# Exponents over two banks and values of two steps together in the last group of a cross-attention, and maxima in pairs in its projections

### Which function is being tuned?

```python
k = ctx @ kw.T + kb            # 6272 x 128, also v
logits_1 = q1 . k1 * SCALING   # per head 64 x 6272
logits_2 = q2 . k2 * SCALING
a1, a2 = softmax(logits_1), softmax(logits_2)
x = x + ((a1 - lam * a2) @ v * (1 - LAMBDA_INIT)) @ out_proj_weight.T + out_proj_bias
x = x + self_attention(layernorm(x))      # tail
x = x + mixture_of_experts(layernorm(x))  # tail
```

### Which lines change?

In the last group an exponent instruction reads two neighbouring banks (1024 columns), and the six banks 0 to 5 serve as three pairs in turn; the small product for the position bias goes to bank 6, behind step 1. The value products of two steps follow every second step. One product of saved sums moves from a middle group to the last. In `ORDER` units 2 to 13 of the maxima stand in pairs behind two units of keys or values.

```diff
--- before.py
+++ after.py
@@ -56,24 +56,28 @@
 KBUF = 3
 
 CAUGHT_UP = 2
-BIAS_AT = 4
-SUMS_AT_ROW = (1, 2, 3, 4, 5, 6)
-SUMS_AT = (11,)
+BIAS_AT = 1
+SUMS_AT_ROW = (2, 3, 4, 5, 6)
+SUMS_AT = (5, 9)
 UNITS_AT = ((1, 1, 1, 1, 1, 1, 2, 1, 1, 2, 1, 1), (1,) * 12, (0,) * 12)
-VALUES_AT = ((0, 0, 0, 0, 2, 2, 1, 1, 1, 1, 1, 0), (2, 0, 1, 1, 1, 1, 1, 1, 1, 1, 1, 0), (2, 0, 1, 1, 1, 1, 1, 1, 1, 1, 1, 0))
+VALUES_AT = ((0, 0, 0, 0, 2, 2, 1, 1, 1, 1, 1, 0), (2, 0, 1, 1, 1, 1, 1, 1, 1, 1, 1, 0),
+             (0, 2, 0, 2, 0, 2, 0, 2, 0, 2, 0, 2))
 SPLIT1 = 4 * CK
 SECOND_AT = 5
 PER_SLOT = 2 * PAIRS + 1
 LAST_E = PER_SLOT * GROUPS - 1
 
+LAST_SLOT = LAST_E + 1 - 2 * PAIRS
 RING_BANK = []
 for e in range(LAST_E + 1):
-    RING_BANK.append(min((4, 5, 6) if e <= PER_SLOT * (GROUPS - 1) else (4, 5, 6, 2, 3),
-                         key=lambda b: max([n for n in range(e) if RING_BANK[n] == b], default=b - 8)))
+    if e < LAST_SLOT:
+        RING_BANK.append(min((4, 5, 6), key=lambda b: max([n for n in range(e) if RING_BANK[n] == b], default=b - 8)))
+    else:
+        RING_BANK.append((e - LAST_SLOT) % 6)
 
 ORDER = [(x.rstrip("0123456789"), int(x.lstrip("kvmqx") or 0)) for x in (
-    "k0 k1 x k2 q0 k3 q1 k4 k5 k6 m0 k7 m1 k8 v0 m2 k9 m3 k10 v1 m4 k11 m5 k12 v2 m6 k13 m7 v3 "
-    "m8 v4 m9 v5 m10 v6 m11 v7 m12 v8 m13 v9 m14 m15").split()]
+    "k0 k1 x k2 q0 k3 q1 k4 k5 k6 m0 k7 m1 k8 v0 k9 m2 m3 k10 v1 k11 m4 m5 k12 v2 k13 m6 m7 v3 v4 "
+    "m8 m9 v5 v6 m10 m11 v7 v8 m12 m13 v9 m14 m15").split()]
 UNITS = [x for x in ORDER if x[0] in "kv"]
 FIRST_PASS1 = sum(1 for x in ORDER[:ORDER.index(("m", 1))] if x[0] in "kv")
 UNIT_BANK = []
@@ -885,6 +889,16 @@
                 act.wait_ge(ring_full, row_entry(g) + 1)
                 nc.scalar.copy(qmax[:, g % 2, :], bank(RING_BANK[row_entry(g)])[:, 0:COLS]).then_inc(ring_read, 1)
 
+            def wide_exponents(g, p):
+                q = PAIRS * g + p
+                n = len(tiles_of(p))
+                e = entry(g, p, 1)
+                b = RING_BANK[e] - 1
+                src = p1[:, b // 2, :, 0:n * COLS] if b < 4 else ring[:, b - 4:b - 2, 0:n * COLS]
+                act.wait_ge(ring_full, e + 1)
+                nc.scalar.activation(probs[:, q % PROBS, :, 0:n, :], src.rearrange("p s (i n) -> p s i n", n=COLS),
+                                     ACT.Exp, scale=SUB ** -0.5 / MSCALE).then_inc(ring_read, 2)
+
             def exponents(g, p):
                 q = PAIRS * g + p
                 n = len(tiles_of(p))
@@ -905,7 +919,7 @@
                 for p in range(PAIRS):
                     if p == PAIRS - 1 and g < GROUPS - 1:
                         max_row(g + 1)
-                    exponents(g, p)
+                    (wide_exponents if g == GROUPS - 1 else exponents)(g, p)
                     if g == 0 and p < len(LATE_V):
                         t0, nt = LATE_V[p]
                         act.wait_ge(unit_full, len(UNITS) + p + 1)
@@ -1003,7 +1017,7 @@
             nc.vector.memset(coef[0:T, :], 1.0 - LAMBDA_INIT).then_inc(coef_done, 1)
             nc.vector.tensor_tensor(xbo[:, :], a_("x")[0:T, :], b_("bo", T), ALU.add).then_inc(xbo_done, 1)
             dve.wait_ge(rel_ps, 1)
-            nc.vector.tensor_copy(relT[:, :], bank(1)[0:H, 0:2 * T - 1]).then_inc(rel_sb, 1)
+            nc.vector.tensor_copy(relT[:, :], bank(6)[0:H, 0:2 * T - 1]).then_inc(rel_sb, 1)
             dve.wait_ge(lam_e, 1)
             nc.vector.tensor_tensor(lamx[:, :], lame[:, 1:2], lame[:, 0:1], ALU.subtract).then_inc(lam_s, 1)
             dve.wait_ge(lam_s, 3)
@@ -1177,7 +1191,7 @@
                     entry_free(entry(g, p, 0))
                     for i in range(2):
                         logits(g, p, 0, i)
-                    if g > 0 and p == CAUGHT_UP:
+                    if 0 < g < GROUPS - 1 and p == CAUGHT_UP:
                         next_values(1)
                     entry_free(entry(g, p, 1))
                     for s, i in ((1, 0), (0, 2), (1, 1), (0, 3)):
@@ -1189,9 +1203,9 @@
                     waiting.append((g, p))
                     units(UNITS_AT[kind][p])
                     if g == GROUPS - 1 and p == BIAS_AT:
-                        pe.wait_ge(p1_empty, U * GROUPS)
+                        pe.wait_ge(ring_read, LAST_SLOT)
                         pe.wait_ge(d_in_s, 16)
-                        pe.matmul(bank(1)[0:H, 0:2 * T - 1], d_("table", 32), d_("onehot", 32),
+                        pe.matmul(bank(6)[0:H, 0:2 * T - 1], d_("table", 32), d_("onehot", 32),
                                   start=True, stop=True).then_inc(rel_ps, 1)
                         pe.wait_ge(b_in_s, 16)
                     if g == GROUPS - 1 and p in SUMS_AT:
```

### What does the profiler show before the change?

The page is one execution under the profiler, slowest core; times in us unless marked ns, Lnnn a source line. Parts: engine busy times, 40 slices in busy tenths (PEclk is TensorE's granted clock), DMA queues, the critical chain, the costliest instruction groups (busy, mean ns, idle before and its releaser), DMA issues.

```text
span 188.4 us, 5689 instructions
## 1 busy us (share of the span) xinstructions
PE 177.3 (94%) x2474; PEld 91.4 (48%) x2474; DVE 144.7 (77%) x204; ACT 134.1 (71%) x272; POOL 85.9 (46%) x79
## 2 busy tenths in 40 slices
PE   7899999999899999999999999999998988997993
PEld 2344467663344344344344335335334334674892
DVE  6468888888999999999999999999992010464382
ACT  3266553497769989998997997997999996032230
POOL 6466369302899999899999990000000000101000
PEclk9999999999999999999999999999999999799999
DMA  6987767585125315336235003100000020000000
GB/s 190 415 276 221 205 210 231 182 275 170 68 74 211 115 56 174 113 114 201 85 115 170 3 5 104 70 0 3 0 3 3 1 60 0 0 3 2 3 3 7
DMA packets 7432, 19.52 MB, mean 104 GB/s; under 512 B 2032, under 2 KB 4592, under 8 KB 7024
## 3 DMA queue, kind: packets, MB, share of 16 engines
q1 hardware_dynamic: 5888, 13.79, 22.4%
q0 software_dynamic: 1232, 4.46, 7.4%
q10 hardware_dynamic: 288, 0.92, 1.5%
HBM read 15.11 MB, written 3.25 MB: 97 GB/s over the span
## 4 chain that ended last, share of the span: by engine, by line
PE 76%; ACT 7%; issue 6%; DVE 6%; DMA 2%; POOLq 0%; POOL 0%; DVEq 0%
PE acc L1113 25%; PE ring L1097 15%; PE p L1065 11%; ACT probs L894 6%; PE ring L1025 6%; DVE mx L953 4%; PE ring L1034 3%; PE acc L1034 3%; DMA wa<-a_in 2%; PE p L429 2%; PE acc L402 2%; PE p L530 1%; PE ring L1081 1%; PE p L1025 1%; ACT vall L861 1%
## 5 line engine op out<-in xcount | busy, mean ns | idle before, releaser
L953 DVE TENSOR_REDUCE mx<-p 128x2 f32<-128x896 f32 x112 | 118.0, 1089 | 3.9 <-PE p L1065 3.3
L894 ACT ACTIVATE probs<-ring 128x512 f32<-128x512 f32 (+1 forms) x197 | 102.1, 572 | 10.3 <-PE ring L1097 9.3
L1113 PE MATMUL acc<-probs,vall 128*18 128x256 f32 x768 | 59.8, 385 | 1.5 <-ACT accs L900 0.5
L1097 PE MATMUL ring<-qmax,kst 64*128 64x128 f16 x743 | 42.4, 219 | 1.1 <-ACT probs L894 0.4
L1097 PEld LDWEIGHTS ring<-qmax,kst 64*128 64x128 f16 x743 | 24.1, 94 | 38.4 <-ACT probs L894 32.4
L1065 PE MATMUL p<-kst,qraw 64*128 64x448 f16 x224 | 41.0, 351 | 0.8 <-DVE mx L953 0.7
L597 POOL TENSOR_TENSOR rstd<-veps,power 64x1 f32<-64x1 f32 x3 | 1.7, 557 | 62.1 <-DVE veps L605 59.6
L822 POOL TENSOR_SCALAR ctxT<-ctxT 128x1024 f32<-128x1024 f32 (+1 forms) x9 | 23.6, 2624 | 3.7 <-DMA ctxT<-w_in 3.1
L1113 PEld LDWEIGHTS acc<-probs,vall 128*18 128x18 f32 x768 | 13.3, 96 | 21.5 <-ACT probs L894 16.9
L1065 PEld LDWEIGHTS p<-kst,qraw 64*128 64x128 f16 x224 | 12.2, 94 | 6.6 <-issue 3.0
L1025 PE MATMUL ring<-ctxT,wk 128*128 128x448 f32 x24 | 11.6, 578 | 0.0
(11 more groups left out here) (212 smaller groups left out, 174.3 us busy)
## 6 DMA issues: line engine op xcount, KB each, us to landing
kst<-key_parts SPq DMA_DIRECT2D x12, 392.0 KB, 3.9
ctxT<-w_in POOLq DMA_DIRECT2D x8, 512.0 KB, 4.2
key_parts<-kparts SPq DMA_DIRECT2D x7, 448.0 KB, 3.2
ctxT<-ctx_in SPq DMA_DIRECT2D x5, 448.0 KB, 7.6
ctxT<-ctx_in ACTq DMA_DIRECT2D x2, 448.0 KB, 5.1
kst<-kparts SPq DMA_DIRECT2D x14, 56.0 KB, 2.7
wb<-b_in SPq DMA_DIRECT2D x1, 614.5 KB, 7.1
kst<-key_parts SPq DMA_DIRECT2D x2, 224.0 KB, 3.1
```

The lines of the kernel that those rows point to most:

```text
L894: nc.scalar.activation(probs[:, q % PROBS, s, 0:n, :], bank(RING_BANK[e])[:, 0:n * COLS].rearrange("p (i n) -> p i n", n=COLS), ACT.Exp, s ...
L953: nc.vector.tensor_reduce(mx[:, g % 2, :, u], p1[:, n % 2, :, 0:UK], AX.X, ALU.max).then_inc(p1_empty, 1)
L1097: return pe.matmul(bank(RING_BANK[entry(g, p, s)])[:, COLS * i:COLS * i + COLS], kst[tile(s), g % KBUF, P * t:P * t + P], qmax[tile(s), g ...
L1113: last = pe.matmul(sums_ps[row:row + 2 * VW, :, :], vall[:, t, g, :], probs[:, q % PROBS, :, i, :], start=(t < 4), stop=(t >= KT - 5), ski ...
```

### How fast was the old version?

| | |
|---|---|
| median of 3 runs | 189.81 us |
| the profiled execution | 190.49 us, span 188.4 us |
| busy of the span | PE 177.3, DVE 144.7, ACT 134.1, POOL 85.9 us |
| maxima, L953 (DVE) | 112 of 1089 ns |
| exponents, L894 (ACT) | 197 of 572 ns |
| values, L1113 (PE) | 768 records, 59.8 us busy |
| 10 to 30 us (projections) | PE 19.99 us busy, DVE 15.76, ACT 11.18 |
| 120 to 135 us (a middle group) | PE 14.93 us busy, DVE 14.97, ACT 13.92 |
| 150 to 155 us (the last group) | PE 4.44 us busy, ACT 4.88, DVE 0.62 |

### What was predicted before the run?

The prediction took ScalarE to bound the last group's steps and TensorE to be full in the projections. From 189.8 us it took 1.5 us (last group) and 0.5 us (projections): 187.8 us, range 186.6 to 189.2 us.

### What happened to the run time?

Faster: a run takes 1.6% less time than it did.

The kernel with the change took 187.02 us, the median of four executions (186.68 to 187.43), against 190.00 us before (four executions, 189.28 to 190.65): a ratio of 0.984, 95% interval 0.981 to 0.988, about 3.0 us less. The prediction said 187.8 us, 186.6 to 189.2, so the time lies in its range, but the gain is half as large again as its sum of 2.0 us. The profiled execution took 187.43 us with a span of 185.3 us.

What follows compares the result with a forecast made beforehand.

Steps and rivals of the forecast that it cites:

- ScalarE has no gap, so it bounds the step: Last group: ScalarE's two exponents take 1.08 us back to back, TensorE needs only 0.92 to 0.96 us a step.
- Two exponents in one save 0.14 us a step: Last group: one 1024-column exponent takes 0.92 us instead of two of 512, saving 1.7 us in twelve steps.
- Values two steps at a time leave TensorE fewer turns: Last group: fewer turns between kinds of product should keep TensorE below ScalarE's step; no separate size given.
- The prediction's 1.5 us for the last group: Last group, net gain: 1.7 us from wide exponents, less 0.2 us for the first exponent's wait and later saved sums.
- 0.5 us survives in the projections: Projections: paired maxima save 1.3 us of TensorE, but later units 12 and 13 and VectorE's 2.18 us leave 0.5 us.
- The rival of a slower kernel: Last group: wide exponent costs as much as two, engines wait, 1.15 us a step, kernel 190.9 us; chance of slower 0.07.

### Why was the prediction right in time and wrong in its mechanism?

**The main cause of the 3.0 us** is two gains that add up: about 1.55 us in the last group and 1.0 us in the projections. A product of saved sums that left a middle group gives 0.15 us more, and the 0.3 us that are left are less than the spread of the executions of before (189.28 to 190.65 us). With the list of the projections changed alone the kernel took 188.75 us against 189.87 us; with the last group changed alone 187.93 us. Within the last group, value products that stand further behind the logits gave 1.15 us: with nothing changed but this distance, the group took 15.93 us instead of 17.08 us. The wide exponents gave 0.70 us on top: with the whole change but exponents of 512 columns the group took 16.23 us, with the whole change 15.53 us. The rest of the change in that group (pairs, banks, one more product of saved sums, the place of the bias product) cost the 0.3 us between 15.93 and 16.23 us; no run shows which of them.

**"ScalarE has no gap, so it bounds the step" was the step that failed.** The prediction read back-to-back exponents at 1.06 us a step as ScalarE's limit. With nothing changed but the distance, value products two steps behind their logits instead of one, the same narrow exponents started every 0.477 us instead of every 0.533 us, the last group shrank from 17.08 to 15.93 us, and the kernel took 188.37 us against 189.74 us. So before the change neither engine was full. What set the step was the way round: values (0.56 us until the next logits begin), logits and their two exponents (1.52 us, from the start of the logits to the end of the second exponent), handing over (0.05 us), 2.13 us for two steps, 1.065 us a step. ScalarE's 0.11 us of slack in each step did not show as a gap, because one exponent's row lasts 0.59 us while the next can start 0.477 us after it: before, the starts were 0.49 us apart within a step and 0.57 us between steps, and at both the rows still touch.

**"Two exponents in one save 0.14 us a step" had nearly the right price and the wrong reason.** A wide exponent starts every 0.905 us, near the 0.92 us taken. That was partly luck: the 0.54 us for 512 columns were half of two overlapping rows, too long for a spacing, and the 0.68 ns a column worked out from them too little, where the spacings of the two widths give 0.84 ns. Against 2 x 0.477 us a wide exponent saves only 0.05 us a step, 0.6 us in twelve steps, near the 0.70 us measured. With the wide exponents and the value products left one step behind, the last group took 17.17 us, nothing gained: one instruction of 1.02 us stands in the way round in place of two narrow ones of 1.09 us together, and it begins later, 0.54 us after its logits began instead of 0.43 us, since it waits for all eight of them. With the products two steps behind it took 15.53 us.

**"Values two steps at a time leave TensorE fewer turns" was the wrong benefit.** Fewer turns do exist: two steps of logits and values took TensorE 1.55 us where single ones took 2 x 0.9 us. But TensorE is not the limit in most of the group, and single value products two steps behind, with wide exponents, gave the same 15.53 us and 186.84 us for the kernel. There ScalarE waited once for TensorE, 0.43 us; with the pairs it lost 0.38 us once at the start of the group. In sum what the pairs brought was their distance. The prediction's 1.5 us for the last group met the 1.55 us measured by luck: the change happened to lengthen the distance as well.

**"0.5 us survives in the projections" was too small by half.** The prediction took 0.26 us for each of five pairs of maxima, 1.3 us together, of which a block of values that now stands ahead of unit 12 of the maxima left 0.2 us; the other 0.3 us it expected from VectorE taking the last two units one behind the other. The mechanism held, a second unit of maxima right behind the first costs 0.19 us of TensorE, but both sizes were off. Unit 12 started 25.17 us after the first product of keys instead of 25.78 us, 0.61 us earlier in spite of that block; a pair with two value blocks took 2.47 us instead of 2.76 us, 0.29 us less, and two of these stand ahead of unit 12. The stretch before them, with the other three pairs, took the same time with the block as without it (20.24 us against 20.25 us, to unit 8). From unit 12 to the end of the first group's maxima it was 2.53 us instead of 2.92 us, 0.39 us less. Together the maxima ended 1.00 us earlier, and all of it reached the end: with the list alone changed the kernel took 1.1 us less.

**The rival of a slower kernel**, a wide exponent as dear as two with both engines waiting for each other at 1.15 us a step, is close to what the wide exponent does at the old distance, where eight steps took 1.13 us each (two products of saved sums included). It did not come about because the change lengthened the distance.

**The tail's 0.73 us in the two profiles is not shown to be the change's.** In the profiled execution of before the granted clock of TensorE was 0.53 from 162.0 to 165.3 us, near the lower of its two levels (1.2 of 2.4 GHz), after small products with short waits for other engines (0.49 us for ScalarE, 0.15 us for VectorE); in the profiled one of after it was 1.00 from 160 to 165 us. With the last group alone changed the clock fell there too, to 0.54, and with the list alone changed the tail took 28.76 us at full clock. The fall comes and goes between executions of one kernel. The clock was below 0.995 in 14 of 33 executions of before, in 3 of 10 with the list alone changed, in 2 of 10 with wide exponents at the old distance, in 1 of 4 with the last group alone changed, in 1 of 4 with wide exponents and single values two steps behind, in none of 10 with nothing but the values a step later, in none of 4 with pairs and narrow exponents, and in none of 4 with the change. Whether the denser last group makes the fall rarer stays open. Among executions at 0.995 or more the median span is 187.5 to 187.6 us before and 184.9 us after; the 2.6 to 2.7 us between them are what projections (1.0 us), middle groups (0.15 us) and last group (1.55 us) give together.

### What carries over to other kernels?

An engine without gaps in its rows need not be full: compare the distance between the starts of two equal instructions here with the shortest distance that the trace shows for them elsewhere, not the busy share. Here the rows of before, looked at one by one, already had 0.49 us next to 0.57 us. Where two engines feed each other in turn, write down the way round once, add its durations, and divide by the steps that it spans; if that is the step that you see, try moving the consumer one step further behind first. Here that was worth 1.15 us and two lines of code, while the cheaper instruction gave nothing without it and 0.70 us behind it.

### What did the runs show of the hardware?

- A ScalarE exponent of 512 columns read from PSUM starts at the closest 0.477 us after the one before it, in all these traces, but has a row of 0.59 us (up to 0.91 us where many follow each other at 0.477 us); one of 1024 columns starts at the closest 0.905 us after the one before it, with a row of 1.02 us or more. Per column that is (905 - 477) / 512 = 0.84 ns, and some 0.05 us fixed. The Trainium skill, Perfetto Trace Analysis, section Optimizing Scalar/DVE Operations, says that the fixed engine time of ScalarE on PSUM is about 51 ns and that the latency in a profile has about twice that, since the other half overlaps with the next instruction. The traces agree with the 51 ns (0.05 us); the fixed part of a row is larger than twice that here, 0.59 us less 512 x 0.84 ns, or 0.16 us.
- Two units of maxima in a row take TensorE 0.55 us, one 0.36 us: the second adds 0.19 us, about half of its own row.
